# Weights of the gated attention split during the spectral stage, and other lags in the heads of width 64

## The edit

`before_gated` allocates the weights, staging buffers, first context and biases ahead of `spectral`, and the fetching and splitting is spread over the spectral stage: SyncE fetches behind x, ScalarE makes the high parts (two weights are scaled in place first), GpSimd the low parts. The barrier between the two stages goes; TensorE waits for the normalised batch instead. The first context's split moves with the weights. In `cross_heads` a third `raw` buffer is added, the lags of the inverse chain and of the output products are others, and VectorE and GpSimd take a head's queries and keys one step later. The order in which `gated` allocates some of its buffers changes too.

```diff
+def before_gated(kit):
+    kit.until_mixture, kit.until_gated = ExitStack(), ExitStack()
+    def sb(name, shape, dt=f32):
+        return kit.sb(name, shape, dt, kit.until_gated)
+    def pair(name, shape):
+        return kit.pair(name, shape, kit.until_gated)
+    kit.stage0 = {"W1": kit.sb("stage1", [P, DC, F0], f32, kit.until_mixture), "W2": kit.sb("stage2", [P, FC0, D], f32, kit.until_mixture)}
+    kit.names2 = ("Wq_c", "Wk_s", "Wv_s", "Wq_s", "Wk_c", "Wv_c", "Wg")
+    kit.W2 = {n: pair("w_" + n, [P, 2 * DC if n == "Wg" else DC, D]) for n in kit.names2}
+    kit.stage = [sb("stage%d" % z, [P, 2 * DC, D]) for z in range(2)]
+    kit.ctxp, kit.ctxT, kit.bias0 = pair("ctxp", [P, DC, S]), sb("ctxT", [P, DC, S]), sb("bias0", [P, 7, DC])
+    kit.staged2 = [Signal(kit, "staged%d" % z, range(4), step=16) for z in range(2)]
+    kit.w_high2, kit.w_low2 = Signal(kit, "w_high", kit.names2), Signal(kit, "w_low", kit.names2)
+    kit.ctx_in, kit.ctx_high, kit.ctx_low = Signal(kit, "ctx_in", range(B), step=16), Signal(kit, "ctx_high", range(B)), Signal(kit, "ctx_low", range(B))
+    kit.bias_in = Signal(kit, "bias0_in", ["bias0"], step=16)
...
+    before_gated(kit)
+    names2, stage, W2, staged2, w_high2, w_low2 = kit.names2, kit.stage, kit.W2, kit.staged2, kit.w_high2, kit.w_low2
...
+            for n, name in enumerate(names2):
+                if n > 1:
+                    SP.wait_ge(w_low2.sem, w_low2[names2[n - 2]])
+                SP.dma_start(stage[n % 2][:, 0:2 * DC if name == "Wg" else DC, :], T[name]).then_inc(staged2[n % 2].sem, staged2[n % 2].inc(n // 2))
+            SP.dma_start(kit.ctxT, T["ctxT"][0]).then_inc(kit.ctx_in.sem, kit.ctx_in.inc(0))
+            SP.dma_start(kit.bias0, T["bias0"]).then_inc(kit.bias_in.sem, kit.bias_in.inc("bias0"))
...
+            def take_weights(name):
+                n = names2.index(name)
+                here = stage[n % 2][:, 0:2 * DC if name == "Wg" else DC, :]
+                A.wait_ge(staged2[n % 2].sem, staged2[n % 2][n // 2])
+                if name in ("Wq_c", "Wq_s"):
+                    A.activation(here, here, ACT.Copy, scale=D ** -0.5).then_inc(a_own.sem, a_own.inc(name))
+                    A.wait_ge(a_own.sem, a_own[name])
+                A.activation(W2[name][0], here, ACT.Copy).then_inc(w_high2.sem, w_high2.inc(name))
+            a_own = kit.own["act"]
+            take_weights("Wq_c")
+            take_weights("Wk_s")
             take(0)
...
-            for b in range(1, B):
-                take(b)
+            take_weights("Wv_s")
+            take(1)
+            take_weights("Wq_s")
+            take_weights("Wk_c")
+            take(2)
+            take_weights("Wv_c")
+            take_weights("Wg")
+            A.wait_ge(kit.ctx_in.sem, kit.ctx_in[0])
+            A.activation(kit.ctxp[0], kit.ctxT, ACT.Copy).then_inc(kit.ctx_high.sem, kit.ctx_high.inc(0))
+            take(3)
...
             G.wait_ge(ones.sem, ones["ones"])
+            def take_weights(name):
+                n = names2.index(name)
+                G.wait_ge(w_high2.sem, w_high2[name])
+                G.tensor_tensor(W2[name][1], stage[n % 2][:, 0:2 * DC if name == "Wg" else DC, :], plain(W2[name][0]), ALU.subtract).then_inc(w_low2.sem, w_low2.inc(name))
+            for name in names2[0:3]:
+                take_weights(name)
             for b in range(B):
+                if b == 1:
+                    for name in names2[3:5]:
+                        take_weights(name)
+                if b == 2:
+                    for name in names2[5:]:
+                        take_weights(name)
+                    G.wait_ge(kit.ctx_high.sem, kit.ctx_high[0])
+                    G.tensor_tensor(kit.ctxp[1], kit.ctxT, plain(kit.ctxp[0]), ALU.subtract).then_inc(kit.ctx_low.sem, kit.ctx_low.inc(0))
...
-        nc.all_engine_barrier()
...
+    W, ctxp, ctxT, bias0, w_low, ctx_in, ctx_high, ctx_low = kit.W2, kit.ctxp, kit.ctxT, kit.bias0, kit.w_low2, kit.ctx_in, kit.ctx_high, kit.ctx_low
...
             def turn(k):
+                PE.wait_ge(own.sem, own["s1 normed", k])
...
-            A.dma_start(bias0, T["bias0"]).then_inc(kit.tables_in.sem, kit.tables_in.inc("bias0"))
-            for n, name in enumerate(names):
-                A.wait_ge(staged[n % 2].sem, staged[n % 2][n // 2])
-                A.activation(W[name][0], stage[n % 2][:, 0:2 * DC if name == "Wg" else DC, :], ACT.Copy, scale=scale.get(name, 1.0)).then_inc(w_high.sem, w_high.inc(name))
...
-                V.wait_ge(w_high.sem, w_high[name])
-                V.scalar_tensor_tensor(W[name][1], stage[n % 2][:, 0:2 * DC if name == "Wg" else DC, :], scale.get(name, 1.0), plain(W[name][0]),
-                                       ALU.mult, ALU.subtract).then_inc(w_low.sem, w_low.inc(name))
-            V.wait_ge(kit.tables_in.sem, kit.tables_in["bias0"])
+            V.wait_ge(kit.bias_in.sem, kit.bias_in["bias0"])
...
-    NHI, NFULL, FOLD = 3, 2, 16
+    NHI, NFULL, NRAW, FOLD = 3, 2, 3, 16
...
-        raw = [sb("raw%d" % z, [HD + 1, S]) for z in range(2)]
+        raw = [sb("raw%d" % z, [HD + 1, S]) for z in range(NRAW)]
...
-        OUTS = ((50, 0, 0), (58, 0, 1), (STEPS + 24, 1, 0), (STEPS + 25, 1, 1))
+        OUTS = ((58, 0, 0), (STEPS + 1, 0, 1), (STEPS + 24, 1, 0), (STEPS + 25, 1, 1))
+        RAW_LAG, INVERSE_LAG, RINV_OUT_LAG, RINV_LAG, ATT_LAG = 15, 17, 19, 21, 24
...
-                    if b or h > 1:
-                        A.wait_ge(att_done.sem, att_done[(b, h - 2) if h > 1 else (b - 1, h - 2 + H1)])
-                    A.activation(raw[h % 2], bk.ap[0:HD + 1], ACT.Copy).then_inc(bk.free, 1)
+                    if nth(b, h) >= NRAW:
+                        A.wait_ge(att_done.sem, att_done[divmod(nth(b, h) - NRAW, H1)])
+                    A.activation(raw[nth(b, h) % NRAW], bk.ap[0:HD + 1], ACT.Copy).then_inc(bk.free, 1)
...
-                for r, of, half in ((3, "q", 0), (5, "k", 0), (6, "q", 1), (6, "k", 1)):
+                for r, of, half in ((4, "q", 0), (6, "k", 0), (7, "q", 1), (7, "k", 1)):
...
-                if (s - 16) % TB == 0 and 0 <= s - 16 < END:
-                    b, h, _ = place(s - 16)
+                u = s - INVERSE_LAG
+                if 0 <= u < END and u % TB == 0:
+                    b, h, _ = place(u)
...
-                if (s - 20) % TB == 0 and 0 <= s - 20 < END:
-                    b, h, _ = place(s - 20)
+                u = s - ATT_LAG
+                if 0 <= u < END and u % TB == 0:
+                    b, h, _ = place(u)
...
-                    V.tensor_tensor(attT[h % 2 * HD:(h % 2 + 1) * HD, h // 2, :], raw[h % 2][0:HD], rinv[h % 2], ALU.mult).then_inc(att_done.sem, att_done.inc((b, h)))
+                    V.tensor_tensor(attT[h % 2 * HD:(h % 2 + 1) * HD, h // 2, :], raw[nth(b, h) % NRAW][0:HD], rinv[h % 2], ALU.mult).then_inc(att_done.sem, att_done.inc((b, h)))
...
-                for r, half in ((3, 0), (6, 1)):
+                for r, half in ((4, 0), (7, 1)):
...
-                u = s - 15
+                u = s - RAW_LAG
...
-                    SP.dma_start(folded[z], raw[z][HD:HD + 1, :].rearrange("p (a f) -> p a f", f=FOLD)).then_inc(folded_in[z].sem, folded_in[z].inc((b, h)))
-                u = s - 17
+                    SP.dma_start(folded[z], raw[nth(b, h) % NRAW][HD:HD + 1, :].rearrange("p (a f) -> p a f", f=FOLD)).then_inc(folded_in[z].sem, folded_in[z].inc((b, h)))
+                u = s - RINV_OUT_LAG
...
-                u = s - 19
+                u = s - RINV_LAG
```

More of the change, by code:

```diff
@@ L468, in gated @@
     own, g_own, averaged, rooted = kit.own["dve"], kit.own["pool"], kit.averaged, kit.rooted
-    kit.until_mixture = ExitStack()
-    kit.stage0 = {"W1": kit.sb("stage1", [P, DC, F0], f32, kit.until_mixture), "W2": kit.sb("stage2", [P, FC0, D], f32, kit.until_mixture)}
+    W, ctxp, ctxT, bias0, w_low, ctx_in, ctx_high, ctx_low = kit.W2, kit.ctxp, kit.ctxT, kit.bias0, kit.w_low2, kit.ctx_in, kit.ctx_high, kit.ctx_low
     with ExitStack() as ph:
@@ L476, in pair @@
             return kit.pair(name, shape, ph)
[L478 to L484, removed]
+        cT, cTp = sb("cT", [P, 2 * DC, S]), pair("cTp", [P, 2 * DC, S])
+        gate, mix = sb("gate", [P, DC, S]), sb("mix", [P, DC, S])
+        prob = [sb("prob%d" % d, [P, TB, S]) for d in (1, 0)][::-1]
+        bq, bgh = sb("bq", [P, 2, DC]), sb("bgh", [P, DC])
+        xp = pair("xp", [P, DC, S])
         Qp = [pair("Q%d" % d, [P, DC, S]) for d in range(2)]
@@ L487, in gated @@
         Vp = [pair("V%d" % d, [P, TB, D]) for d in range(2)]
-        prob = [sb("prob%d" % d, [P, TB, S]) for d in range(2)]
         PT = [pair("PT%d" % z, [P, S]) for z in range(3)]
         nmax, rsum, rinv = sb("nmax", [P, 8]), sb("rsum", [P, 8]), sb("rinv", [P, 8])
[L491 to L500, removed]
+        src_high = Signal(kit, "src_high", [(k, w) for k in range(B) for w in ("x0", "x1")])
         high = Signal(kit, "s2_high")
@@ L662, in take_source @@
```

(20 more changed lines are left out.)

## The computation

```python
x = _layernorm(x + _L0_attn_ref(x, ...))                  # spectral filter and Golay correction
x = _layernorm(x + _L0_xattn_ref(x, ctx_1024, ...))       # gated attention, both directions
x = _layernorm(x + _L0_ffn_ref(x, ...))
x = _layernorm(x + _L1_attn_ref(x, ...))
x = _layernorm(x + _L1_xattn_ref(x, ctx_1024, ...))       # 16 heads of width 64
x = _layernorm(x + _L1_ffn_ref(x, ...))

def _L0_xattn_ref(char_emb, subword_emb, ...):
    scores = jnp.einsum('bqh,bkh->bqk', Q_char, K_sub) * scale
    char2sub = jnp.einsum('bqk,bkh->bqh', jax.nn.softmax(scores, axis=-1), V_sub)
    scores2 = jnp.einsum('bqh,bkh->bqk', Q_sub, K_char) * scale
    sub2char = jnp.einsum('bqk,bkh->bqh', jax.nn.softmax(scores2, axis=-1), V_char)
    gate = jax.nn.sigmoid(jnp.einsum('blh,oh->blo', gate_in, Wg) + bg)
    return gate * char2sub + (1 - gate) * sub2char

def _L1_xattn_ref(x, context, Wq, Wk, Wv, Wo, bo):
    q = (x @ Wq).reshape(b, n, H, DH)
    k = (context @ Wk * SCALE).reshape(b, m, H, DH)
    v = (context @ Wv).reshape(b, m, H, DH)
    attn = jax.nn.softmax(jnp.einsum('bihd,bjhd->bhij', q, k), axis=-1)
    out = jnp.einsum('bhij,bjhd->bihd', attn, v).reshape(b, n, H * DH)
    return out @ Wo + bo
```

## Baseline

| | before |
|---|---|
| median of three runs | 2144.26 us (2138.64 to 2145.36) |
| the profiled execution: its own time | 2145.24 us |
| the profiled execution: span | 2143.9 us |
| PE busy | 1685.2 us, 79% |
| DVE busy | 1222.8 us, 57% |
| ACT busy | 1035.0 us, 48% |
| POOL busy | 976.2 us, 46% |
| mean granted TensorE clock | 0.905 |
| PE busy, 1400 to 1500 us | 86.16 of 100 us, granted clock 0.98 |
| PE busy, 1500 to 1600 us | 92.01 of 100 us, granted clock 1.00 |
| PE busy, 1600 to 1700 us | 87.20 of 100 us, granted clock 0.95 |

### Its profile

The page is one execution under the profiler, slowest core; times in us unless marked ns, Lnnn a source line. Parts: engine busy times, 40 slices in busy tenths (PEclk is TensorE's granted clock), DMA queues, the critical chain, the costliest instruction groups (busy, mean ns, idle before and its releaser), DMA issues. The chain is left out here.

```text
span 2143.9 us, 23819 instructions
## 1 busy us (share of the span) xinstructions
PE 1685.2 (79%) x7419; PEld 1232.0 (57%) x7419; DVE 1222.8 (57%) x2325; ACT 1035.0 (48%) x1979; POOL 976.2 (46%) x816
## 2 busy tenths in 40 slices
PE   5488895899935787878882888998988998669892
PEld 3376674687733565656652556665655666456661
DVE  5455554666646685959853555565565565352224
ACT  1143443555511584857772665665755666242220
POOL 0000001343323474756770565665555566138884
PEclk9789998899975798989995999999999999869996
DMA  1130001444335221313002010111111111128776
GB/s 52 49 105 1 30 20 56 148 123 127 70 86 128 70 45 51 73 40 89 21 1 96 21 41 22 30 55 26 26 38 41 31 28 45 63 62 194 184 180 160
DMA packets 96787, 146.17 MB, mean 68 GB/s; under 512 B 22711, under 2 KB 61820, under 8 KB 93830
## 3 DMA queue, kind: packets, MB, share of 16 engines
q1 hardware_dynamic: 64960, 102.68, 16.6%
q0 software_dynamic: 18432, 26.36, 6.8%
q10 hardware_dynamic: 13270, 15.60, 2.4%
HBM read 101.83 MB, written 36.41 MB: 64 GB/s over the span
## 5 line engine op out<-in xcount | busy, mean ns | idle before, releaser
L2134 POOL TENSOR_TENSOR STp_lo_use<-ST_use,STp_hi_use 128x512 fp32r<-128x512 f32 x256 | 336.7, 1327 | 104.9 <-ACT ST_use L1985 101.1
L1667 POOL TENSOR_TENSOR STp_lo<-ST,STp_hi 128x512 fp32r<-128x512 f32 x192 | 254.2, 1341 | 142.7 <-ACT ST L1435 142.0
L1981 ACT ACTIVATE STp_hi_use<-bank 128x512 fp32r<-128x512 f32 x256 | 152.9, 597 | 178.1 <-PE bank L1919 174.9
L1431 ACT ACTIVATE STp_hi<-bank 128x512 fp32r<-128x512 f32 x256 | 158.8, 620 | 83.4 <-PE bank L1369 82.8
L1556 DVE TENSOR_REDUCE nmax<-bank 128x1 f32<-128x512 f32 x256 | 168.9, 680 | 42.2 <-PE bank L1358 41.8
L1358 PE MATMUL bank<-rows_k,rows_q 65*128 65x512 f32 x256 | 126.0, 501 | 62.9 <-DVE nmax L1556 44.3
L2049 DVE TENSOR_REDUCE nmax_use<-bank 128x1 f32<-128x512 f32 x256 | 170.1, 682 | 6.9 <-PE bank L1893 4.2
L1435 ACT ACTIVATE ST<-bank 128x512 f32<-128x512 f32 x256 | 160.1, 625 | 0.0
L1985 ACT ACTIVATE ST_use<-bank 128x512 f32<-128x512 f32 x256 | 151.7, 593 | 2.2 <-POOL STp_lo_use L2134 2.2
L1893 PE MATMUL bank<-ks,qs 128*128 128x512 f32 x256 | 112.2, 440 | 25.2 <-DVE nmax_use L2049 13.2
L2140 POOL CAST q<-qs 64x512 fp32r<-64x512 f32 x64 | 40.0, 625 | 197.7 <-ACT qs L2028 195.5
(11 more groups left out here) (425 smaller groups left out, 4610.6 us busy)
## 6 DMA issues: line engine op xcount, KB each, us to landing
stage<-in_W SPq DMA_DIRECT2D x16, 1024.0 KB, 4.9
Wgu<-in_Wgu SPq DMA_DIRECT2D x32, 384.0 KB
rows_q<-hop_scratch SPq DMA_DIRECT2D x32, 256.0 KB, 4.3
ks<-ks SPq DMA_DIRECT2D x64, 128.0 KB, 2.3
rinv<-rinv_scratch SPq DMA_DIRECT2D x64, 128.0 KB, 3.0
rows_k<-hop_scratch SPq DMA_DIRECT2D x24, 256.0 KB, 5.5
hop_scratch<-qkp_hi SPq DMA_DIRECT2D x20, 256.0 KB
Wda<-in_Wdn SPq DMA_DIRECT2D x32, 128.0 KB
```

The costliest lines, as they stand in the source:

```text
L1431: A.activation(STp[u % NHI][0], bk.ap, ACT.Exp)
L1667: G.tensor_tensor(STp[u % NHI][1], ST[u % NFULL], plain(STp[u % NHI][0]), ALU.subtract).then_inc(low["pool"].sem, low["pool"].inc(u))
L1981: A.activation(STp[u % NHI][0], bk.ap, ACT.Exp)
L2134: G.tensor_tensor(STp[u % NHI][1], ST[u % NFULL], plain(STp[u % NHI][0]), ALU.subtract).then_inc(low["pool"].sem, low["pool"].inc(u))
```

## Measured

The kernel now needs 1.7% less time.

| | before | after |
|---|---|---|
| median | 2144.81 us | 2109.97 us |
| range | 2138.64 to 2145.60 us (4 runs) | 2103.16 to 2111.07 us (4 runs) |
| ratio of after to before | | 0.9834, 95% interval 0.9806 to 0.9862 |
| the profiled execution: its own time, span | 2145.24, 2143.9 us | 2103.16, 2101.8 us |

A forecast was written before the change was run, and what follows sets the result against it. Weight fetching and splitting was taken to bound the seam, and TensorE, idling where VectorE is late, the heads; gains of 18 + 29 = 47 us, taken as 45, bring 2144 to 2099 us, between 2078 and 2120.

The forecast's parts named there:

- the seam of the first two stages: Between first stage and gated attention: first projection starts near 92.6 instead of 112.4 us, about 20 us gained, net 18.
- the heads of width 64: TensorE sets the pace and idles where VectorE is late; 14 us of attT waits and 15 us of maxima waits go, together 29.
- the bias products and the split of x: Between last normalisation and first projection: 2.0 us for the split of x, 0.5 us allowed for the bias products.
- the lengthening of the first stage: Inside the first stage: price of the preload, put at 2 us, from ScalarE waiting for fetches.
- ScalarE's last copy: First stage, last block: ScalarE waits ahead of this copy for fetches whose buffers GpSimd frees late; 2 us.
- The output products: In the heads, moved eight steps later: TensorE's 14.0 us in four waits for attT should go whole.
- The maxima: In the heads: taking halves one step later brings VectorE to its maxima earlier; 15 of 40.5 us of waits won.
- waits that come back: Over both stages: some of the 47 us gain returns as other waits, so 45 us was taken.

## Afterwards

### Why the prediction was right, and where it was off

**What was forecast.** 2099 us, between 2078 and 2120, from a gain of 18 us at the seam of the first two stages and 29 us in the heads of width 64, less 2. It came out at 2110 us, a ratio of 0.9834 (0.9806 to 0.9862). The direction and the range held; the gain was 35 us and not 45. In the traces the two terms come out nearly as added up (18.5 us at the seam and 26.6 us in the heads, against 45), but with luck in both: in each, two misses cancel, as told below. Another 4 us were gained between the two stages and 7 us were lost in the routing behind the heads, which makes the 42 us of the traces; the medians show 7 us less than these two traced executions.

**The main cause.** Two groups of waits were taken away. At the seam, TensorE had stood 20 us while seven weights and a context were fetched and split; it now stands 7 us, and everything up to the heads comes about 20 us earlier in the trace. In the heads, TensorE waits 41.7 us less for what VectorE makes (maxima 43.7 to 15.1 us; attT, the scaled heads, 22.8 to 9.7 us), gets 16 us of other waits for it, and the stage is 26.6 us shorter (677.8 to 651.2 us). Measured by themselves, the first stage's half gave a ratio of 0.9946 and the heads' half 0.9934.

**The seam: the size was right.** The prediction had two and a half microseconds between the last normalisation and the first projection, namely the bias products and the split of x. They are 91.42 to 93.88 us, 2.5 us. It put 2 us on the lengthening of the first stage; 1.3 us were measured.

**But not for the reason given.** It blamed ScalarE's last copy, which would wait for the fetches. That copy is 1.3 us later (60.21 against 58.90) and TensorE stood 0.72 us for it, but the block's later steps were still 1.45 us ahead of before, so it cost nothing in the end. What lengthened the stage was, first, VectorE beside GpSimd: four normalising operations took 6.38 us where they take 1.38 us when GpSimd is quiet, while GpSimd was splitting weights. That turned a lead of 1.45 us into a lag of 0.34 us. The other 1.0 us came in the last block, where TensorE's products stayed longer at a granted clock of 0.50 (1.91 against 1.17 us for one group of four). The prediction had a term for neither, and that its 2 us is near the 1.3 us is luck. That GpSimd's work is what held VectorE is read from the timeline; no run moved that work alone.

**The output products: right.** The four waits of 3.5 us for attT, 14 us in the stretch that was read, were to go whole. They are gone; over the stage 22.8 us became 9.7 us, which is the one wait at the stage's end, behind the last head (8.8 us before).

**The maxima: right in mechanism, the sum mis-sized.** The prediction held that taking the halves of queries and keys (qs and ks, which ScalarE makes) one step later lets VectorE reach its maxima earlier, and counted 15 of 40.5 us as won. Of the 43.7 us of the whole stage 28.6 us went. But it added this to the 14 us as if the two were separate, and they are not:

| changed in the heads | ratio to before | stage | TensorE's waits | TensorE busy | granted clock |
|---|---|---|---|---|---|
| nothing | | 677.8 us | 85.2 us | 595.2 us | 0.97 |
| the later takes alone | 1.0061 (1.0038 to 1.0083) | 678.5 us | 77.4 us | 602.9 us | 0.95 |
| everything but the later takes | 0.9995 (0.9972 to 1.0017) | 667.1 us | 74.2 us | 595.2 us | 0.97 |
| later takes and later output products, the chain's lags and two raw buffers as before | 1.0064 (1.0036 to 1.0093) | 693.4 us | 81.3 us | 613.6 us | 0.94 |
| everything in the heads | 0.9934 (0.9909 to 0.9959) | 658.2 us | 59.9 us | 600.5 us | 0.95 |

(Stage, waits ahead of products, busy time and clock are those of one traced execution each; the waits and the busy time make up the stage within 3 us.) With the later takes alone VectorE arrived earlier at the transfers of the inverse chain and stood there (13.5 to 28.7 us), with the maxima behind it. Without them its wait for qs stood at 105.7 us. Alone, the two take 8 and 11 us off TensorE's waits; together they take 25 us. An engine that works in order, freed from one wait, meets the next.

The waits are half of it. The two kernels that became slower waited less than the kernel before. What grew in their stages is TensorE's busy time for the same products, by 8 and 18 us, at a lower granted clock: the first waited fewer times, but 22 times for 2 us or more, against 12 before. In its trace a wait of 2.4 us ends at 1224.3 us, and TensorE's clock is 0.50 from 1226 to 1228 us and 1.00 again from 1230 to 1232 us. But the whole of the heads' changes also ran at 0.95 with only 12 such waits, so the number of long waits doesn't settle the clock by itself, and no run tested it. Nor do the stages hold all of the loss: with the takes alone the stage is 0.7 us longer and the runs are 11.5 us slower, 7 us of which the trace has in the routing.

**What came back.** The prediction took 2 us for waits that come back. The traces show 9.1 us ahead of three products where the next batch's context is split (no releaser in the profile, and the kernel with the later takes alone has them too, the one without them not), 5.5 us more for the row of maxima's transfer, and 1.9 us for GpSimd's low halves, about 16 us in all. So the forecast won 29 us and gave back 2, where 41.7 us were won and 16 given back: both sizes were off, and their errors cancel. With the heads changed and nothing else, the gain is smaller than the 29 us: 14 us of the time (0.66% of 2140) and 19.6 us of the trace.

**The clock.** A further 7 us of the traced gain was lost behind the heads, in the first products of the routing, which ran at a granted clock of 0.50 instead of 0.82 and took 23 us instead of 16. TensorE had stood 6.3 us before them in both kernels. Nothing in this stretch was changed and the prediction had no term for it. It was 0.82 too with either half of the change alone, and 0.50 in the three kernels that had parts of the heads' half and in the second trace of the whole change; what decides it is not shown.

**What stays open.** The first stage's half alone is worth 20 us in its trace and 11.5 us by the ratio of its runs, and why its runs fall in two groups 10 us apart was not found. Whether the halves are worth more together than apart can't be told from the intervals. And the third `raw` buffer wasn't tried apart from the lags.

### What to carry to other kernels

When one engine of a pipeline works in order and waits in several places, don't add up the worth of the places: take one wait away and the engine reaches the next earlier, so a shift that lets it run ahead should come with a shift in the transfers that it meets behind it. Here the chain's longer lags alone cost nothing (0.9995), and the earlier arrival without them made the kernel slower twice (1.0061 and 1.0064). Compare TensorE's busy time as well as its waits: in both slower kernels the waits had fallen and the busy time had risen. And filling an idle engine is not free: look at what its neighbour's operations take beside it (6.38 us instead of 1.38 here), and not only at the idle time.

### What the runs showed of the hardware

A VectorE instruction was held here for as long as GpSimd worked without a gap, over several instructions. In the heads of the kernel after, the scaling of a head (two inputs in SBUF, median 0.69 us) took 5.53 us once in each batch. The timeline of VectorE there:

```profile
1413.18 5.53 DVE L2144 TENSOR_TENSOR attT<-raw,rinv 64x512 f32<-64x512 f32 x1
1418.64 0.67 DVE L2096 TENSOR_REDUCE nmax_use<-bank 128x1 f32<-128x512 f32 x1
```

and of GpSimd in the same stretch:

```profile
1413.04 1.29 POOL L2183 TENSOR_TENSOR STp_lo_use<-ST_use,STp_hi_use 128x512 fp32r<-128x512 f32 x1
1414.29 0.74 POOL L2195 TENSOR_TENSOR summed<-X,bo_use 128x256 f32<-128x256 f32 x1
1414.99 1.28 POOL L2183 TENSOR_TENSOR STp_lo_use<-ST_use,STp_hi_use 128x512 fp32r<-128x512 f32 x1
1416.22 0.73 POOL L2195 TENSOR_TENSOR summed<-X,bo_use 128x256 f32<-128x256 f32 x1
1416.90 1.27 POOL L2183 TENSOR_TENSOR STp_lo_use<-ST_use,STp_hi_use 128x512 fp32r<-128x512 f32 x1
```

The scaling ends 0.5 us after the fifth GpSimd instruction. What it then cost TensorE stands right behind:

```profile
1419.37 0.79 PE L1940 MATMUL bank<-ks,qs 128*128 128x512 f32 x1 [3.71 <-DVE nmax_use L2096]
```

Four such waits, the longest 3.7 us, make up the whole 14.9 us that the kernel still waits for maxima ahead of this product, and the longest scaling was 4.3 us before the change and 6.2 us with the chain's lags alone, so it goes with where the lags put the scaling against GpSimd's work. The Trainium skill, in "SBUF — State Buffer", section "SBUF: two separate sides", calls this an exclusive lock that the one who starts first holds for the whole instruction, against a VectorE operation with two SBUF inputs or in a two-port mode. The 5.53 us agree that it is exclusive, and show more: five adjoining instructions of GpSimd went through before VectorE's one. The normalisation that took 6.38 us instead of 1.38 has one tensor in SBUF and scalars, of the kind that the Trainium skill, in "VectorE: DVE Perf Modes", section "Mode 2×_2P — use both read ports for one tensor", names for that mode; whether it ran in it the trace doesn't say, only that it was held likewise.

The granted clock of the routing's first products was 0.50 in five profiled executions and 0.82 in three, always after a wait of TensorE of 6.3 us, and between the kernel before and after it moved the time by 7 us with none of the routing's lines changed. In the heads, the same products took TensorE from 594.3 to 613.6 us, at mean granted clocks of 0.97 and 0.94.
